# Cross-attention and mixture-of-experts kernel: experts' weights loaded as 112 and 15 rows, the gate from still token tiles, orders written anew

## The chip, the cores and the metric

One core of a Trainium2 chip. The metric is device microseconds (us) of one execution of the whole program, lower is better. The profile is one execution on the same chip; its times are us from the start of the span, the time from the first to the last instruction that the profiler shows.

## The reference, cut to what matters

Four batches of 512 tokens of width 128 go through a cross-attention block and then through a gated layer of experts, each with a residual.

```python
x = x + xattn(ctx, layernorm(x), mask, ...)      # 2 heads of 64; keys: 77 of ctx (masked) and the 512 tokens
h = layernorm(x)
gates = softmax(h @ Wg + bg)                     # 8 experts
top_k_gates, top_k_idx = top_k(gates, 2)
all_out = einsum('bsh,eho->bseo', h, W) + b      # every expert for every token
x = x + sum(top_k_gates * all_out[top_k_idx])
```

In the attention q and k are normalised per head (root mean square), the softmax runs over 589 keys, and the result goes through Wo.

## The kernel before, in words

There are five instruction streams: TensorE (PE), VectorE (DVE), ScalarE (ACT), GpSimd (POOL) and SyncE (SP), which issues most loads and all stores. Each of the first four works through a table at the head of the file (`TENSOR`, `VECTOR`, `SCALAR`, `GPSIMD`): a job is a name, a part and a number, and each engine does its jobs strictly in the table's order. In `TENSOR` a fourth word names the PSUM banks of the job. Semaphores tie the streams together, and a job that waits holds up everything behind it on its engine.

The attention's front is done in eight half batches (`FRONT`, units 0 to 7): `stats1`, `rstd1` and `apply1` normalise 256 tokens, `xT` transposes them, `lnT` copies them out, `qkv` multiplies, `sq`, `ssq`, `rq` and `qkn` normalise q and k, `qkT` transposes them, `qkH` and `qkL` split them into a rounded part and a rest. The context goes through `ctx_stats`, `ctx_apply`, `ctxT`, `ckv` and so on once. Then, for each batch, `score b 0` to `b 4` (four tiles of 128 keys and the 77 of the context, three rounded passes each, L981), `exp`, `value b 0` to `b 4` (L999), and the sums of the probabilities: `e01` and `e23` on POOL add tiles in pairs (L440, L447) so that `den` on PE (L1018) has less to add. `dens`, `denT`, `proj` and `x2` finish the attention.

The experts' part has one job per batch or per tile of 128 tokens. `stats2`, `rstd2` and `apply2` (L804) normalise; `l2T` transposes a batch, `l2H` and `l2L` split it. The mean is taken out of the weights in place of the tokens: `weS` on POOL (L423) subtracts the last row of each expert's weights from the other 127 rows, and the last row of the tile holds the bias, against which stands a 1 in the tokens. `weH` (ACT) and `weL` (POOL, L428) split the weights into rounded part and rest. The loads for this are issued by SP, after those of x: `We_sb` from 127 rows of W (L354), `We_last` from one row copied to 127 partitions (L355), and one row of biases (L356); `weS` waits for all three (L422). `Wg`, the gate's weights, come the same way with 8 columns (L350, L351) and are subtracted in `wgS`.

The gate: `gate` on PE (L1062) holds the gate's weights still, 32 columns wide, and streams 128 tokens of `l2H` and of `l2L` as fp32, four tiles stacked in one bank; ACT copies the bank out (`gs`, L618), `gateT` transposes it (L1071), and DVE reads the logits from PSUM (`logits`, `mark`, `top`), ACT taking the exponentials (`gexp`). `low` and `high` are the first and last four experts of a tile, three rounded matmuls of 512 columns each (L1082 to L1084). The low half is weighted by ACT (`scale`, L636) and summed by POOL (`pair`, L473, L474); the high half by DVE (`sum`, L871, eight instructions for two tiles); `res` on POOL (L481) adds both and SP stores two tiles.

Of the code the change touches the tables, the loads in the SP block, `weS`, `wgS`, `weH`, `gate` and `logits`; `gs` and `gateT` go. What decides the order around it:

```python
GPSIMD = """ ... rq 2 0   e01 0 0   e23 0 0   rq 4 0
    rq 5 0   weS 0 0   e01 1 0   e23 1 0   xbo 2 0   wgS 0 0   rstd2 0 0   rq 6 0 ...
```

Of the kernel before, what the change touches and what calls it, by code (L numbers as in the profile page):

```python
# [5 lines left out]
ALU = mybir.AluOpType  # L6
# [21 lines left out]
    weights 0 0 0   weights2 0 0 1   xT 0 0 0   xT 1 0 2   qkv 0 0 45   ctxT 0 0 0   qkv 1 0 23   xT 3 0 0   ckv 0 0 67  # L28
    qkv 3 0 01   qkT 0 0 4   xT 2 0 5   qkT 1 0 2   maskT 0 0 3   qkv 2 0 45   ckT 0 0 3   score 0 0 67   score 0 1 01
    score 0 2 23   qkT 3 0 6   value 0 0 7   score 0 3 01   value 0 1 -   score 0 4 23   value 0 2 -   xT 4 0 0  # L30
    xT 7 0 1   value 0 3 -   xT 5 0 1   value 0 4 -   qkT 2 0 0   qkv 4 0 23   qkv 5 0 45   score 1 3 01   xT 6 0 6
    den 0 0 7   score 1 0 01   proj 0 0 67   score 1 1 23   denT 0 0 0   value 1 0 1   score 1 2 45   value 1 1 -
    score 1 4 23   value 1 2 -   qkT 5 0 0   value 1 3 -   qkT 4 0 2   value 1 4 -   qkv 6 0 45   score 2 3 01
    score 2 0 23   den 1 0 6   qkv 7 0 01   score 2 1 67   score 2 2 23   qkT 6 0 4   value 2 0 5   score 2 4 67
    value 2 1 -   l2T 0 0 4   qkT 7 0 0   proj 1 0 12   value 2 2 -   denT 1 0 3   gate 0 0 0   value 2 3 -
    score 3 0 67   value 2 4 -   score 3 3 01   den 2 0 4   proj 2 0 52   score 3 1 67   denT 2 0 3   value 3 0 4
    score 3 2 01   l2T 1 0 6   gateT 0 0 7   value 3 1 -   score 3 4 23   value 3 2 -   gate 1 0 5   value 3 3 -
    gateT 1 0 5   low 0 3 6   value 3 4 -   den 3 0 7   proj 3 0 01   denT 3 0 7   high 0 0 2   low 0 2 3   high 0 1 6
    low 0 0 4   low 0 1 5   high 0 2 3   high 0 3 7   l2T 2 0 4   low 1 3 2   low 1 2 5   gate 2 0 4   low 1 1 2
    gateT 2 0 4   low 1 0 6   high 1 3 3   high 1 1 5   high 1 2 7   high 1 0 6   l2T 3 0 2   low 2 2 4   gate 3 0 7  # L40
    low 2 3 0   low 2 1 1   gateT 3 0 4   low 2 0 7   high 2 1 5   high 2 2 0   high 2 3 6   high 2 0 4   low 3 2 7
    low 3 3 1   high 3 2 0   high 3 3 2   low 3 0 1   low 3 1 3   high 3 1 4   high 3 0 5
# [1077 lines left out]
```

## Time and profile before

| | us |
|---|---|
| median of the two timed runs | 140.63 (139.19 and 142.07) |
| the profiled execution's own time | 139.26 |
| its span, first to last instruction | 137.5 |
| PE busy | 104.7 (76% of the span) |
| DVE, POOL busy | 81.9 each (60%) |
| ACT busy | 68.0 (49%) |

The profiled execution is 1.37 us below the median and at the faster run; 1.76 us of its time lie outside the span. A busy time says how long an engine had something in it, and an idle stretch on an engine is put down to what released it. Matmuls are pipelined, so the duration of a row can be longer than the step from it to the next. x4 or x16 in a row counts instructions that the view merged.

### The profile page before, as it was taken

Reading aid. Unit: us, or ns where it says so; the run is one execution under the profiler, and the core shown is the slowest. Engines: PE = TensorE matmul, PEld = TensorE weight load, DVE = VectorE, ACT = ScalarE, POOL = GpSimd, SP = SyncE. Lnnn points to the kernel's source line nnn. Section 1 sums busy time; section 2 is a strip of 40 time slices with the busy share of each in tenths; the row PEclk is TensorE's granted clock in tenths of the full one; section 3 lists DMA queues with packets and bytes.
Section 4 is the critical chain, followed back from the end, with each engine's and each line's share of the span. In section 5 each row is a group of like instructions: output and inputs, shape, how many; then the busy total and the mean of one; then the engine's idle time right before and its main releaser. Section 6 shows DMA issues by size and latency. Waiting matters only on the chain.

```text
span 137.5 us, 2250 instructions
## 1 busy us (share of the span) xinstructions
PE 104.7 (76%) x651; PEld 57.7 (42%) x651; DVE 81.9 (60%) x334; ACT 68.0 (49%) x153; POOL 81.9 (60%) x92
## 2 busy tenths in 40 slices
PE   0575996999999999000039999999999998499940
PEld 0242564733555335000024553454348865277720
DVE  0636599984454527000003546699696999999980
ACT  2241366878777466000004983465435876186640
POOL 2632869989973000004999593279920898629993
PEclk9999999999999999855556999999999999999997
DMA  3454000000000000000000000000000002011121
GB/s 124 93 115 154 12 22 24 22 22 27 24 22 22 22 27 22 22 22 12 0 0 0 0 5 0 0 0 7 0 0 0 0 7 76 0 41 37 39 76 38
DMA packets 6600, 3.90 MB, mean 28 GB/s; under 512 B 2252, under 2 KB 6204, under 8 KB 6589
## 3 DMA queue, kind: packets, MB, share of 16 engines
q1 hardware_dynamic: 5757, 3.40, 8.4%
q10 hardware_dynamic: 832, 0.36, 1.0%
q8 instruction: 5, 0.08, 0.3%
q14 instruction: 6, 0.05, 0.1%
HBM read 2.71 MB, written 1.05 MB: 27 GB/s over the span
## 4 chain that ended last, share of the span: by engine, by line
PE 39%; issue 21%; POOL 14%; DVE 13%; SPq 5%; ACT 3%; DMA 2%; POOLq 1%; ACTq 0%; DVEq 0%
PE PS L999 11%; PE PS L981 8%; PE PS L933 6%; PE PS L1018 4%; POOL pair L473 4%; DVE part L871 3%; POOL rqk L406 2%; DMA mask<-in_mask_BxS_bk_dram 2%; PE PS L1039 2%; DVE l L804 2%; POOL low L474 2%; POOL e L440 2%; SPq L340 2%; POOL e L447 2%; PE PS L944 2%
## 5 line engine op out<-in xcount | busy, mean ns | idle before, releaser
L636 ACT ACTIVATE scaled<-PS,w 128x128 f32<-128x128 f32 x64 | 17.9, 382 | 7.2 <-PE PS L1084 4.3
L804 DVE TENSOR_SCALAR l<-x,mv,rstd 128x127 f32<-128x127 f32 x16 | 8.5, 593 | 20.3 <-POOL rstd L460 20.3
L586 ACT ACTIVATE probs<-PS,shift 128x1024 f32<-128x1024 f32 x16 | 17.7, 1117 | 4.8 <-PE PS L981 4.2
L1018 PE MATMUL PS<-e,ones 128*32 128x256 f32 x64 | 5.1, 447 | 16.1 <-POOL e L447 16.1
L999 PE MATMUL PS<-probs,V_sb 128*64 128x512 f32 x64 | 17.3, 618 | 0.0
L473 POOL TENSOR_TENSOR pair<-scaled 128x512 f32<-128x512 f32 x8 | 10.4, 1295 | 10.2 <-ACT scaled L636 9.5
L933 PE MATMUL PS<-WT,lnT 128*128 128x384 f32 x32 | 15.1, 608 | 1.0 <-ACT lnT L515 0.9
L423 POOL TENSOR_TENSOR We_sb<-We_sb,We_last 127x1024 f32<-127x1024 f32 x1 | 2.3, 2340 | 21.3 <-DMA We_sb<-in_L_ffn_b_dram 21.3
L406 POOL TENSOR_TENSOR rqk<-msq,half 128x8 f32<-128x8 f32 x8 | 13.3, 1661 | 0.7
L1082 PE MATMUL PS<-WeH,l2H 128*128 128x512 f32 x32 | 13.6, 425 | 0.1
L1083 PE MATMUL PS<-WeL,l2H 128*128 128x512 f32 x32 | 12.7, 396 | 0.0
L1084 PE MATMUL PS<-WeH,l2L 128*128 128x512 f32 x32 | 12.7, 396 | 0.0
L596 ACT COPY den_sb<-PS 128x256 f32<-128x256 f32 x4 | 1.5, 372 | 20.1 <-PE PS L1018 20.1
L440 POOL TENSOR_TENSOR e<-probs,probs 128x1024 f32<-128x1024 f32 x4 | 9.5, 2365 | 1.1 <-ACT probs L586 1.1
L1018 PEld LDWEIGHTS PS<-e,ones 128*32 128x32 f32 x64 | 1.9, 121 | 18.8 <-issue 18.3
L933 PEld LDWEIGHTS PS<-WT,lnT 128*128 128x128 f32 x32 | 6.9, 234 | 6.4 <-issue 3.1
L447 POOL TENSOR_TENSOR e<-probs,probs 128x1024 f32<-128x1024 f32 x4 | 9.4, 2359 | 0.0
L871 DVE SCALAR_TENSOR_TENSOR part<-PS,w,part 128x128 f32<-128x128 f32 x32 | 8.9, 339 | 0.0
L728 DVE SCALAR_TENSOR_TENSOR QL<-PS,gain,QH 128x256 fp32r<-128x256 f32 x8 | 3.9, 482 | 7.8 <-ACT KH L542 7.8
L716 DVE TENSOR_TENSOR qkn<-PS,rqk 128x512 f32<-128x512 f32 x8 | 5.5, 689 | 4.9 <-POOL rqk L406 4.8
L523 ACT ACTIVATE qksq<-PS 128x512 f32<-128x512 f32 x8 | 4.8, 600 | 6.1 <-PE PS L933 6.0
L981 PE MATMUL PS<-QH,KH 64*128 64x512 f32 x32 | 7.5, 467 | 0.0
(131 smaller groups left out, 235.9 us busy)
## 6 DMA issues: line engine op xcount, KB each, us to landing
out_dram<-x SPq DMA_DIRECT2D x8, 128.0 KB, 1.7
x_sb<-in_x_dram SPq DMA_DIRECT2D x3, 256.0 KB, 3.5
We_sb<-in_L_ffn_W_dram SPq DMA_DIRECT2D x1, 508.0 KB
We_last<-in_L_ffn_W_dram SPq DMA_DIRECT2D x1, 508.0 KB
x_sb<-in_x_dram SPq DMA_DIRECT2D x2, 128.0 KB, 2.6
Wlkv_sb<-in_L_xattn_Wlkv_dram ACTq DMA_DIRECT2D x1, 128.0 KB, 2.9
ctx_sb<-in_ctx_dram SPq DMA_DIRECT2D x1, 115.5 KB
Wkv_sb<-in_L_xattn_Wkv_dram ACTq DMA_DIRECT2D x1, 96.0 KB, 3.6
```

The lines of the kernel that those rows point to most:

```text
L406: pool.tensor_tensor(rqk[:, b, a:e], msq[:, b, a:e], half[:, 0:2 * H * (e - a)].rearrange("p (t h) -> p t h", h=2 * H), ALU.pow).then_inc( ...
L473: step(pool.tensor_tensor(pair[:], s[:, :, 0:EH // 2], s[:, :, EH // 2:EH], ALU.add))
L586: act.activation(probs[p % 2][n][:], ps[:], ACT.Exp, bias=shift[:, 0:1], scale=1.0).then_inc(probs_made, 1)
L636: last = act.activation(scaled[k][:, n % 2, e], ps[:, e], ACT.Copy, scale=w[:, m, e:e + 1])
L871: last = dve.scalar_tensor_tensor(dst, bank("high", p, 2 * n + i)[:, e * C:(e + 1) * C], w[:, b * T + t, EH + e:EH + e + 1], src, ALU.mult ...
L933: last = pe.matmul(both("qkv", p, 0)[:, t - a, 0:3 * C], lnT[:, b % 2, t * P:(t + 1) * P], WT[:], start=True, stop=True)
L981: last = pe.matmul(both("score", p, n)[0:P if n < T else M, h], k, queries[r, p % 2], start=(step == 0), stop=(step == 2))
L999: last = pe.matmul(bank("value", p, 0)[h * D:(h + 1) * D, :], v, pr, start=(n == 0), stop=(n == KT - 1))
L1018: last = pe.matmul(bank("den", p, 0)[r, 0:c], ones[0:rows], src[0:rows, h, g * c:(g + 1) * c], start=(i == 0), stop=(i == len(sources) - 1))
L1082: pe.matmul(dst, lH, rH, start=True, stop=False)
L1083: pe.matmul(dst, lH, rL, start=False, stop=False)
L1084: pe.matmul(dst, lL, rH, start=False, stop=True).then_inc(done, 1)
```

## The change

The experts' weights are loaded in two pieces, 112 rows and 15, and the copied row goes to 128 partitions; so do the gate's weights and their copied row. The subtractions still take 127 rows. The gate holds a token tile still and streams 16 columns of the gate's weights, which `wgsplit` on DVE has split into a rounded part and a rest; three passes for each of four token tiles. The logits then lie with tokens on partitions, so that the copy and the transpose go, and DVE reads them from the gate's own bank. All four tables are written anew.

```diff
-    rq 5 0   weS 0 0   e01 1 0   e23 1 0   xbo 2 0   wgS 0 0   rstd2 0 0   rq 6 0   rq 7 0   e01 2 0   e23 2 0
+    ctx_rk 0 0   rq 3 0   rq 2 0   wgS 0 0   rstd1 5 0   xbo 0 0   rstd1 7 0   e01 0 0   rstd1 6 0   e23 0 0   weS 0 0
+    rq 4 0   rq 5 0   e01 1 0   xbo 1 0   e23 1 0   rq 7 0   rq 6 0   rstd2 0 0   e01 2 0   xbo 3 0   e23 2 0
...
-    GW = 32
+    GW = 16
...
-        We_last = sb("We_last", [P - 1, E, C])
+        We_last = sb("We_last", [P, E, C])
...
+        WgH = sb("WgH", [P, GW], F32R)
+        WgL = sb("WgL", [P, GW], F32R)
...
-            "gate": lambda p, n: (gs_made, after("act", "gs", p)),
-            "gateT": lambda p, n: (marks_made, after("dve", "mark", p)),
+            "gate": lambda p, n: (marks_made, after("dve", "mark", p)),
...
-            sp.dma_start(Wg_sb[:], Wg[0:P - 1]).then_inc(Wg_in, 16)
-            sp.dma_start(Wg_last[:], Wg[P - 1:P].to_broadcast([P - 1, E])).then_inc(Wg_in, 16)
+            sp.dma_start(Wg_sb[:], Wg).then_inc(Wg_in, 16)
+            sp.dma_start(Wg_last[:], Wg[P - 1:P].to_broadcast([P, E])).then_inc(Wg_in, 16)
...
-            sp.dma_start(We_sb[0:P - 1], We[:, 0:P - 1].rearrange("e h o -> h e o")).then_inc(We_in, 16)
-            sp.dma_start(We_last[:], We[:, P - 1:P].rearrange("e h o -> h e o").to_broadcast([P - 1, E, C])).then_inc(We_in, 16)
+            for r in (slice(0, P - 16), slice(P - 16, P - 1)):
+                sp.dma_start(We_sb[r], We[:, r].rearrange("e h o -> h e o")).then_inc(We_in, 16)
+            sp.dma_start(We_last[:], We[:, P - 1:P].rearrange("e h o -> h e o").to_broadcast([P, E, C])).then_inc(We_in, 16)
...
-                pool.wait_ge(We_in, 48)
+                pool.wait_ge(We_in, 64)
...
-            def gs_(p, n):
-                act.copy(gsb[0:(e - a) * GW, p], bank("gate", p, 0)[0:(e - a) * GW, 0:P]).then_inc(gs_made, 1)
...
+            def wgsplit_(p, n):
+                dve.wait_ge(WgS_made, 1)
+                dve.wait_ge(Wg_zeroed, 2)
+                dve.wait_ge(bg_in, 16)
+                dve.tensor_copy(WgH[:], WgS[:]).then_inc(WgH_made, 1)
+                dve.wait_ge(WgH_made, 1)
+                dve.tensor_tensor(WgL[:], WgS[:], WgH[:].bitcast(F32), ALU.subtract).then_inc(WgL_made, 1)
...
-                for i, tokens in enumerate((l2H, l2L)):
-                    for t in range(a, e):
-                        last = pe.matmul(bank("gate", p, 0)[(t - a) * GW:(t - a + 1) * GW, 0:P], WgS[:],
-                                         tokens[:, b % 2, t * P:(t + 1) * P].bitcast(F32), start=(i == 0), stop=(i == 1))
+                for t in range(a, e):
+                    for i, (tokens, W) in enumerate(((l2H, WgH), (l2H, WgL), (l2L, WgH))):
+                        last = pe.matmul(bank("gate", p, 0)[:, (t - a) * GW:(t - a + 1) * GW],
+                                         tokens[:, b % 2, t * P:(t + 1) * P], W[:], start=(i == 0), stop=(i == 2))
...
-                pe.transpose(bank("gateT", p, 0)[:, r], gsb[r, p], ident[r, r]).then_inc(gateT_done, 1)
```

POOL, from the second sum of batch 0 to those of batch 1, in the kernel before (probs1 is batch 1; L405 and L406 together are one `rq`):

```order
L447 TENSOR_TENSOR e23<-probs0_2,probs0_3 128x1024
L405 TENSOR_SCALAR msq<-ssq 128x8
L406 TENSOR_TENSOR rqk<-msq,half 128x8
L405 TENSOR_SCALAR msq<-ssq 128x8
L406 TENSOR_TENSOR rqk<-msq,half 128x8
L423 TENSOR_TENSOR We_sb<-We_sb,We_last 127x1024
L440 TENSOR_TENSOR e01_1<-probs1_0,probs1_1 128x1024
L447 TENSOR_TENSOR e23<-probs1_2,probs1_3 128x1024
```

The same place in the changed kernel:

```order
L447 TENSOR_TENSOR e23<-probs0_2,probs0_3 128x1024
L423 TENSOR_TENSOR We_sb<-We_sb,We_last 127x1024
L405 TENSOR_SCALAR msq<-ssq 128x8
L406 TENSOR_TENSOR rqk<-msq,half 128x8
L405 TENSOR_SCALAR msq<-ssq 128x8
L406 TENSOR_TENSOR rqk<-msq,half 128x8
L440 TENSOR_TENSOR e01_1<-probs1_0,probs1_1 128x1024
L453 TENSOR_TENSOR x_sb<-x_sb,bo_b 128x512
L447 TENSOR_TENSOR e23<-probs1_2,probs1_3 128x1024
```

`weS` (L423) has moved ahead of `rq 4` and `rq 5`; the sums of batch 1 stand behind all three in both kernels.

DVE near the start, in the kernel before (stat and mv are the statistics of the second batch's first tokens to be read, cxh the normalised context, maskf the context's mask):

```order
L700 TENSOR_SCALAR xh<-x_sb,mv,rstd 128x128 x4
L661 SCALAR_TENSOR_TENSOR gain<-qk_cols 128x1
L674 CAST maskf<-mask 4x77
L688 BN_STATS stat<-x_sb 128x6 x2
L691 BN_AGGR mv<-stat 128x2 x2
L745 TENSOR_SCALAR cxh<-ctx_sb,cmv,crstd 77x96 x4
```

The same place in the changed kernel:

```order
L704 TENSOR_SCALAR xh<-x_sb,mv,rstd 128x128 x2
L656 SCALAR_TENSOR_TENSOR gain<-qk_cols 128x1
L692 BN_STATS stat<-x_sb 128x6 x2
L695 BN_AGGR mv<-stat 128x2 x2
L749 TENSOR_SCALAR cxh<-ctx_sb,cmv,crstd 77x96 x4
```

The mask's conversion has left this place; it now stands behind `apply1 4`, 25 rows later. Half of the four normalising instructions has moved ahead of the context's statistics.

DVE around the end of the last batch's attention, in the kernel before (l is `apply2 2`, esm to w are `top 1`, rden to x are `x2 3`, part and acc are `sum`):

```order
L804 TENSOR_SCALAR l<-x,mv,rstd 128x127 x4
L845 TENSOR_REDUCE esm<-eg 128x4
L847 SCALAR_TENSOR_TENSOR ew<-marked,eg 128x32
L849 RECIPROCAL erc<-esm 128x4
L850 TENSOR_TENSOR w<-ew,erc 128x32
L775 RECIPROCAL rden<-PS 128x4 x2
L779 SCALAR_TENSOR_TENSOR x2a<-PS,rden,x_sb 128x128 x4
L783 SCALAR_TENSOR_TENSOR x<-PS,rden,x2a 128x128 x4
L871 SCALAR_TENSOR_TENSOR part<-PS,w,x 128x128 x2
```

The same place in the changed kernel:

```order
L875 SCALAR_TENSOR_TENSOR part<-PS,w,x 128x128 x2
L875 SCALAR_TENSOR_TENSOR part<-PS,w,part 128x128 x4
L875 SCALAR_TENSOR_TENSOR acc<-PS,w,part 128x128 x2
L849 TENSOR_REDUCE esm<-eg 128x4
L851 SCALAR_TENSOR_TENSOR ew<-marked,eg 128x32
L853 RECIPROCAL erc<-esm 128x4
L854 TENSOR_TENSOR w<-ew,erc 128x32
L808 TENSOR_SCALAR l<-x,mv,rstd 128x127 x4
L779 RECIPROCAL rden<-PS 128x4 x2
L783 SCALAR_TENSOR_TENSOR x2a<-PS,rden,x_sb 128x128 x4
L787 SCALAR_TENSOR_TENSOR x<-PS,rden,x2a 128x128 x4
```

One of the eight sums, that of tiles 2 and 3 of batch 0, has moved ahead of the last `x2`; PE accordingly does `high 0 2` and `high 0 3` ahead of `den 3`, and `low 0 3` behind it.

## Rows read from the trace of the kernel before

**Rows 1.** The page's part 2: the span in 40 slices, busy tenths and granted clock.
```profile
PE   0575996999999999000039999999999998499940
PEclk9999999999999999855556999999999999999997
```

**Rows 2.** The waits: engine, line, for whom; us in total, times, longest.
```profile
POOL We_sb L423 <- DMA We_sb<-in_L_ffn_b_dram: 21.3, 1, 21.3
```

**Rows 3.** Timelines of SP, DVE, POOL and PE: start, us, engine, line, operation, [idle before].
```profile
6.62 0.43 SPq L343 DMA_DIRECT2D x_sb<-in_x_dram  x1
...
11.34 0.19 DVE L674 CAST maskf<-mask 4x77 f32<-4x77 uint8 x1 [3.34 <-DMA mask<-in_mask_BxS_bk_dram]
...
13.75 22.77 SPq L355 DMA_DIRECT2D We_last<-in_L_ffn_W_dram  x1
36.57 23.85 SPq L356 DMA_DIRECT2D We_sb<-in_L_ffn_b_dram  x1
...
40.76 1.66 POOL L406 TENSOR_TENSOR rqk<-msq,half 128x8 f32<-128x8 f32 x1
63.74 2.34 POOL L423 TENSOR_TENSOR We_sb<-We_sb,We_last 127x1024 f32<-127x1024 f32 x1 [21.32 <-DMA We_sb<-in_L_ffn_b_dram]
66.04 2.34 POOL L440 TENSOR_TENSOR e<-probs,probs 128x1024 f32<-128x1024 f32 x1
...
70.93 1.08 PE L1018 MATMUL PS<-e,ones 128*32 128x256 f32 x8 [16.13 <-POOL e L447]
```

**Rows 4.** Windows: start:end, length, busy (x) of PE PEld DVE ACT POOL, clock, DMA share, GB/s.
```profile
58.00:60.00 2.00, 0.00 (x0) 0.00 (x0) 0.00 (x0) 0.00 (x0) 0.00 (x0) 0.50 0.07 22
...
70.90:74.50 3.60, 3.57 (x26) 1.70 (x27) 1.01 (x4) 0.73 (x2) 3.27 (x6) 0.50 0.00 0
...
104.00:134.30 30.30, 25.55 (x136) 18.56 (x134) 29.03 (x124) 18.35 (x67) 22.09 (x25) 1.00 0.09 31
...
9.00:12.00 3.00, 2.80 (x4) 1.05 (x4) 0.62 (x4) 0.87 (x3) 0.00 (x0) 1.00 0.65 201
```

**Rows 5.** DMA issues: tile, engine, operation, size, median us to landing.
```profile
x_sb<-in_x_dram SPq DMA_DIRECT2D x3, 256.0 KB, 3.5
```

**Rows 6.** The gate: chain pieces (start, us), weight loads on the timeline, and a group of loads.
```profile
84.18 0.57 PE PS L1062 x16
...
99.21 0.26 PE PS L1071
...
77.16 0.42 PEld L944 LDWEIGHTS PS<-ident,qkn 128*128 128x128 f32 x4 [0.36 <-issue]
...
81.64 0.97 PEld L1039 LDWEIGHTS PS<-WoT,oT 64*128 64x128 f32 x16 [0.17 <-issue]
...
L1082 PEld LDWEIGHTS PS<-WeH,l2H 128*128 128x128 f32 x32 | 6.1, 190 | 2.6 <-ACT scaled L636 0.5 <-DVE acc L871 0.4 <-DVE marked L836 0.3
```

**Rows 7.** The last part: chain pieces (a matmul, one sum), the last residual, and L804 (min/median/max).
```profile
99.47 0.23 PE PS L1082
...
106.83 1.55 DVE part L871 x6
108.38 0.52 DVE acc L871 x2
...
134.64 0.72 POOL L481 TENSOR_TENSOR x<-low,acc 128x256 f32<-128x256 f32 x1
...
L804 DVE TENSOR_SCALAR l<-x,mv,rstd x16: 331/337/2390, 73.5 to 115.6; 128x127 f32<-128x127 f32 x16
```

**Rows 8.** PE's jobs about `qkT 4`: its timeline row, and chain pieces of equal jobs.
```profile
50.06 0.66 PE L944 MATMUL PS<-ident,qkn 128*128 128x128 f32 x4
...
32.63 1.01 PE PS L999 x4
33.64 0.37 PE PS L924 x2
...
81.71 1.09 PE PS L1039 x16
```

More of the change, by code:

```diff
@@ L27 @@
 TENSOR = """
[L28 to L42, printed above, removed]
+    weights 0 0 0   xT 0 0 1   qkv 0 0 01   xT 1 0 2   weights2 0 0 3   ctxT 0 0 4   qkv 1 0 67   ckv 0 0 23   xT 2 0 4
@@ new lines @@
+    xT 3 0 5   qkT 0 0 4   qkv 3 0 01   qkv 2 0 67   qkT 1 0 5   score 0 0 45   score 0 1 23   score 0 2 01   ckT 0 0 4
+    value 0 0 5   qkT 3 0 2   value 0 1 -   maskT 0 0 3   score 0 3 01   qkT 2 0 6   value 0 2 -   xT 5 0 3   xT 4 0 4
+    score 0 4 01   value 0 3 -   xT 7 0 4   score 1 0 23   value 0 4 -   score 1 1 01   qkv 4 0 23   score 1 3 67
+    qkv 5 0 01   value 1 0 4   score 1 2 67   den 0 0 5   value 1 1 -   score 1 4 23   qkT 4 0 5   value 1 2 -
+    qkT 5 0 0   proj 0 0 12   value 1 3 -   denT 0 0 3   value 1 4 -   xT 6 0 0   qkv 7 0 67   score 2 2 45   qkv 6 0 01
@@ new lines @@
+    den 1 0 2   score 2 0 45   score 2 1 23   proj 1 0 67   value 2 0 4   denT 1 0 5   score 2 3 23   score 2 4 01
+    value 2 1 -   qkT 6 0 2   value 2 2 -   qkT 7 0 3   value 2 3 -   l2T 0 0 2   value 2 4 -   score 3 0 01   den 2 0 3
+    score 3 1 45   gate 0 0 2   proj 2 0 36   l2T 1 0 7   denT 2 0 0   score 3 3 45   value 3 0 1   high 0 2 2
+    score 3 2 45   gate 1 0 7   value 3 1 -   score 3 4 45   value 3 2 -   high 0 3 0   value 3 3 -   value 3 4 -
+    den 3 0 3   proj 3 0 20   denT 3 0 1   low 0 2 3   low 0 3 4   high 0 1 5   low 0 1 6   high 0 0 3   low 0 0 2
@@ L61 @@
[L61 to L64 removed]
+    consts 0 0   stats1 0 0   stats1 1 0   apply1 0 0   ctx_stats 0 0   apply1 1 0   gain 0 0   stats1 2 0
@@ L65 @@
+    logits 0 0   mark 0 0   l2L 1 0   top 0 0   x2 2 0   logits 1 0   stats2 2 0   mark 1 0   sum 0 1   top 1 0
+    apply2 2 0   x2 3 0   stats2 3 0   sum 0 0   l2L 2 0   sum 1 1   logits 2 0   mark 2 0   apply2 3 0   top 2 0
+    sum 1 0   l2L 3 0   sum 2 1   logits 3 0   mark 3 0   top 3 0   sum 2 0   sum 3 1   sum 3 0
 """
 GPSIMD = """
-    ident 0 0   rstd1 0 0   blanks 0 0   rstd1 1 0   ctx_rstd 0 0   rstd1 3 0   rstd1 2 0   rq 0 0   rq 1 0   ctx_rk 0 0
-    rq 3 0   xbo 1 0   xbo 0 0   rstd1 6 0   rstd1 7 0   rstd1 4 0   rstd1 5 0   rq 2 0   e01 0 0   e23 0 0   rq 4 0
@@ L73 @@
+    rq 4 0   rq 5 0   e01 1 0   xbo 1 0   e23 1 0   rq 7 0   rq 6 0   rstd2 0 0   e01 2 0   xbo 3 0   e23 2 0
+    rstd2 1 0   weL 0 0   xbo 2 0   e01 3 0   e23 3 0   rstd2 2 0   pair 0 1   res 0 1   pair 0 0   rstd2 3 0   pair 1 1
+    res 0 0   pair 1 0   res 1 1   res 1 0   pair 2 0   pair 2 1   res 2 1   res 2 0   pair 3 0   pair 3 1   res 3 0
+    res 3 1
 """
@@ L1086, in _ @@
             does = dict(weights=weights_, weights2=weights2_, maskT=maskT_, xT=xT_, qkv=qkv_, qkT=qkT_, ctxT=ctxT_, ckv=ckv_, ckT=ckT_,
-                        score=score_, value=value_, den=den_, denT=denT_, proj=proj_, l2T=l2T_, gate=gate_, gateT=gateT_,
+                        score=score_, value=value_, den=den_, denT=denT_, proj=proj_, l2T=l2T_, gate=gate_,
                         low=lambda p, n: experts("low", p, n, 0, low_done),
```

79 lines of the change are left out of this document (33 added, 46 removed).

## The prediction

> **What bounds the kernel now.** I read the slices first. The reader is to see TensorE (PE) at nine or ten tenths nearly all the way, and in the middle four slices of nothing, with the granted clock falling to 0.5 in them and staying low one slice longer [rows 1]. So the kernel is a PE program with one hole. The list of waits has at its head GpSimd (POOL), idle 21.3 us once, for the experts' weights [rows 2]. The timelines give the order: POOL ended `rq 5` at 40.76 + 1.66 = 42.42, its next job was `weS`, and that could begin only at 63.74; the sums of batch 1, needed by `den 1` on PE, stood behind it in POOL's order. PE came to `den 1` at 54.8 and, after 16.13 us of waiting for the sum `e23`, went on at 70.93 [rows 3].
>
> Why the weights came so late is the next question. SyncE (SP) issued both big loads by 13.75 us, and its queue was then full: the issue of `We_last` lasted 22.77 us, that of the biases 23.85 us [rows 3]. Meanwhile the DMA engines moved 22 GB/s at a share of 0.07, about one engine of sixteen; between 9 and 12 us the loads of x ran at 201 GB/s and a share of 0.65 [rows 4]. Two loads of 508 KB (127 rows of eight times 512 bytes) are 1.04 MB, and at 22 GB/s that is 47 us; from 14 us on this gives 61, and the trace has 63.7. So each 127-row load went through one engine, whereas loads of 128 rows and 256 KB land 3.5 us after their issue [rows 5]. The number of rows, not of bytes, is what differs.
>
> **The change part by part**, against the profiled execution's own 139.26 us (span 137.5, and 1.76 outside it; 1.4 below the median of the runs shown).
>
> *The loads.* By the 128-row case, 1.04 MB at 201 GB/s is 5.2 us, with 3.5 us to land at most beside it. Issued from about 12 us, the weights are there by about 21 us. `weS` now stands two `rq` jobs earlier in POOL's order, but no earlier than some 35 us (42.4 less two such jobs is 39, and a little more for what else has moved; an estimate), so the cover is 14 us. Bounds: if the 15-row piece went through one engine it would need 60 KB at 22 GB/s, 2.8 us; if `We_last` alone did, 24 us, and `weS` would start about 40. Both are inside the cover or just at its edge, so the term hangs on this little. The Trainium skill, page "DMA: Bandwidth & Descriptors", section on why a DMA increments its semaphore by 16, says that a load issued from SP is split over the largest number of engines, up to 16, that divides the slowest dimension on both sides: one engine for 127 rows, which the trace's share of 0.07 agrees with, and 16 and 15 engines for the pieces here, which no row shows yet. By that rule the landing would be the 21 us above, by the one-engine bound for the small piece 24; the sum is the same.
>
> With the weights there, POOL goes through `weS`, `rq 4`, `rq 5`, `e01 1`, `e23 1` without the 21.3 us. `weS` (2.34 us) now lies in front of `rq 4` and delays it by at most that, while PE wants its product in `qkT 4` only several jobs later. From 42.4 us the sums of batch 1 need some 6 us (twice 2.34 and the addition between them, an estimate), so they end near 49, and PE came to `den 1` at 54.8. What is late next is nothing that I can see in this stretch. Term: -16.1, bounds -12 (a wait of 4 us in its place) to -16.1.
>
> *The clock.* From 70.9 to 74.5 us PE was busy 3.57 of 3.60 us at a granted clock of 0.50, the 1.2 GHz level, after it had stood idle; at full clock the same work takes half [rows 4]. Without the hole there is no reason for the fall. Term: -1.8, bounds 0 to -1.8.
>
> *The mask.* DVE stood 3.34 us at the start for the mask's load, until 11.34 [rows 3]. It moves away; the next job needs the second batch of x, issued at 6.62 and landing 3.5 us later, at about 10.1 [rows 3, 5]. `cxh`, for which PE waited, comes 1.2 us sooner. Term: -1.2, bounds 0 and -3.3.
>
> *The gate.* Out goes per batch 0.57 us of sixteen small matmuls and 0.26 us of transpose on PE, 0.83 [rows 6]; the copy on ACT goes too, where there is room (ACT is busy half of the span). In come twelve matmuls of 16 columns, each with a load of a 128x128 token tile. No row has that form. Bounds from loads: sixteen half-height loads in 0.97 us, 0.06 each, gives 0.7; a load of a rounded tile lasts 190 ns by itself, which gives 2.3. I take the middle row, four 128x128 fp32 loads in 0.42 us, 0.105 each: 1.26, hence +0.43 per batch [rows 6]. The first two gates lie where PE is full: +0.9 (bounds -0.3 to +2.9). The last two lie in the last part, where DVE is full (below): 0. The wait from gate to logits gets shorter by copy and transpose; DVE had other work in it, so I count nothing. `wgsplit` adds two small instructions on DVE, in a stretch where DVE has room: 0. Reading the logits in PSUM is as before.
>
> *The last part.* From 104 us DVE is busy 29.03 of 30.30 us while PE is not full [rows 4]: DVE sets the end. One of its eight sums, 1.55 + 0.52 = 2.07 us, moves ahead of the last `x2`, into a stretch where DVE has room: -2.1 [rows 7]. PE pays with two `high` jobs ahead of `den 3` for one `low`: one job of three matmuls, 0.23 us each, +0.7. At the very end two residuals stand behind the last sum in place of one: 0.72 less what overlapped, +0.5 [rows 7]. Together -0.9.
>
> Sum: -16.1 - 1.8 - 1.2 + 0.9 - 0.9 = -19.1, and 139.26 - 19.1 = 120.2 us.
>
> **The rivals.**
>
> *More than that.* PE is idle outside the hole too, at the start and from 104 us on. If the new orders use this (the whole 3.3 us of the mask's wait come back, and the last `apply2` is not blocked, 2.05 us, as below), the time is 120.2 - 2.1 - 2.05 = about 116. For it: the orders are new throughout. Against it: what stands in the way at the start is x itself, by rows 3 and 5.
>
> *POOL and DVE in each other's way.* `apply2` (L804) takes 331 ns an instruction, but up to 2390 ns where POOL works at the same time [rows 7], about 2.05 us more for such a job. During the hole POOL did its sums and `weS` while DVE stood still; closed, all that lies beside DVE's work. If two further jobs are hit on the path, 120.2 + 4.1 = 124.3. For it: the spread in that row. Against it: only rare instructions are hit, and DVE has room outside the last part. The Trainium skill, page "SBUF — State Buffer", section "SBUF: two separate sides", states the rule: VectorE in its two-port modes and GpSimd share a port pair, and who starts first keeps it for the whole instruction. The trace agrees with that as far as the 2390 ns go.
>
> *The split doesn't spread the load.* Then the weights still land at 63.74, and now `rq 4` and `rq 5` wait behind `weS`: it ends at 66.1, and `rq 4` and the normalisation after it (1.66 us and two shorter ones, an estimate of 2.5) let `qkT 4` begin at 68.6. The new order lets PE reach `qkT 4` without two `value` jobs, `proj 0` and three transposes that stood ahead of it at 50.06: 2.02 + 1.09 + 2 x 0.37 + 0.66 = 4.5 us less [rows 8]. So PE stops at 45.6, goes on 2.3 us sooner than at 70.93, but with 4.5 + (54.8 - 50.06) = 9.2 us more to do: +6.9, less the 1.2 of the other terms: 144.9, slower. It decides from a landing later than about 41 us, where `rq 4` would make PE wait. For it: no row shows 112 or 15 rows. Against it: every 128-row load in the trace.
>
> **How the numbers follow.** Forecast 120.2 (its own range 117 to 123.5): 0.68. More: 0.15. In each other's way: 0.12. No spread: 0.03. The 0.02 left is for several waits that together eat the gain, to within 2% of before; about 2% is what a measurement of this kernel can tell from no change. All but the last two are faster by far more than that: faster 0.95, same 0.02, slower 0.03. All terms at their good ends give about 114, at their bad ends about 130; with a tenth left out on either side the range is 115.5 to 125.5.
>
> **What would show it right or wrong.** Right: `weS` in its place without a wait, near 36 us; DMA near 200 GB/s about 12 to 18 us and then nothing until the stores; no slice of PE under seven tenths between 15 and 85 us, and a granted clock of 1.00 there; a gate's twelve matmuls in 0.7 to 2.3 us; seven sums behind the last `x2`, and DVE full to the end. Wrong: a wait of over 2 us on PE for POOL, or an `issue` of 20 us on SP (the loads are not spread), or DVE idle in the last part, for then something else sets the end.

## The result, and the profile after

The changed kernel takes 129.65 us (median of 11 runs, 128.74 to 132.71) against 141.39 us for the kernel before (10 runs, 138.90 to 142.07). The ratio is 0.932, 95% interval 0.929 to 0.935: faster, by half of the 19 us that were forecast, and above the range. In some executions of either kernel the clock is lower (the kernel before then takes 141 to 142 us, otherwise about 139.0); the ratios, the times of the experiments (medians, with their range) and the rows are of the others alone, and the profile of the changed kernel shown here is that of `e1_after_again` (129.68 us, span 127.9).

The slices answer to [rows 1]: the hole of four slices is gone, and there is a new one of one slice, at 74 to 77 us, with two slices of a lower clock behind it. The transfer rate is over 200 GB/s in two slices and near nothing from the eighth until the stores. Two more slices lie under seven tenths behind the start: 19 to 22 us, where PE waits for the first `score`, and 64 to 67 us, ahead of `l2T 0`.

```profile
PE   0469994999999999999969908999999999599800
...
PEclk9999999999999999999999995599999999999995
...
GB/s 111 122 96 204 213 76 31 0 5 0 3 0 0 3 5 0 0 0 0 5 0 0 3 0 0 5 0 0 0 0 0 46 3 41 44 41 0 82 0 82
```

The waits of the changed kernel answer to [rows 2]. POOL's 21.3 us for the weights are not among them. PE waits for DVE instead: 3.5 us at line 1053 (`l2T`) for `apply2` at line 808, and 1.8 us at line 985 (the first `score`) for `KL`.

```profile
PE PS L1053 <- DVE l L808: 3.5, 1, 3.5
...
PE PS L985 <- DVE KL L734: 1.8, 1, 1.8
```

The timelines of SP, POOL and PE answer to [rows 3]. The loads of 112 and 15 rows are issued in 0.95 us, that of the last row in 0.40, with no issue of 20 us. `weS` runs in its place at 33.96 without a wait, and `den 1` (line 1022) at 54.02 without one.

```profile
11.00 0.95 SPq L354 DMA_DIRECT2D We_sb<-in_L_ffn_W_dram  x2
11.99 0.40 SPq L355 DMA_DIRECT2D We_last<-in_L_ffn_W_dram  x1
...
33.96 2.37 POOL L423 TENSOR_TENSOR We_sb<-We_sb,We_last 127x1024 f32<-127x1024 f32 x1
...
54.02 1.07 PE L1022 MATMUL PS<-e,ones 128*32 128x256 f32 x16
```

Now the new hole, on the timelines of DVE, POOL and PE. `apply2 1` is four instructions of 0.33 us. It began at 70.79, as POOL ended `rstd2 1`, and took 6.15 us. POOL had three jobs in a row behind `rstd2 1`: `weL`, `xbo 2` and `e01 3`. The two rows of the kernel before stand last: there `apply2 0` took 1.11 us and `apply2 1`, beside `weL` alone, already 3.16, and PE did not stand for it.

```profile
70.79 6.15 DVE L808 TENSOR_SCALAR l<-x,mv,rstd 128x127 f32<-128x127 f32 x4 [1.42 <-POOL rstd L460]
...
70.72 2.36 POOL L428 TENSOR_TENSOR WeL<-We_sb,WeH 128x1024 fp32r<-128x1024 f32 x1
73.03 1.27 POOL L453 TENSOR_TENSOR x_sb<-x_sb,bo_b 128x512 f32<-128x512 f32 x1
74.26 2.34 POOL L440 TENSOR_TENSOR e<-probs,probs 128x1024 f32<-128x1024 f32 x1
...
77.08 1.09 PE L1053 MATMUL PS<-ident,l 128*128 128x128 f32 x4 [3.50 <-DVE l L808]
...
73.49 1.11 DVE L804 TENSOR_SCALAR l<-x,mv,rstd 128x127 f32<-128x127 f32 x4 [18.91 <-POOL rstd L460]
89.67 3.16 DVE L804 TENSOR_SCALAR l<-x,mv,rstd 128x127 f32<-128x127 f32 x4 [1.42 <-POOL rstd L460]
```

In narrow windows of the same timeline the first of its instructions took 2.38 us, the second and the third 3.60 together:

```profile
70.79 2.38 DVE L808 TENSOR_SCALAR l<-x,mv,rstd 128x127 f32<-128x127 f32 x1 [1.42 <-POOL rstd L460]
...
73.08 3.60 DVE L808 TENSOR_SCALAR l<-x,mv,rstd 128x127 f32<-128x127 f32 x2
```

Within 0.1 us the first ends as `weL` does (73.08), the second as `xbo 2` does (74.30), the third as `e01 3` does (76.60), and the fourth takes its 0.33. Each of these three POOL jobs holds one instruction. In the new order PE has `l2T 1` right behind `gate 0` and `proj 2`, and so it stood.

The windows answer to [rows 4]: the stall, the clock after it, and the last part from the end of the last `x2`.

```profile
73.60:77.08 3.48, 0.00 (x0) 0.03 (x1) 3.48 (x6) 0.00 (x0) 3.00 (x2) 0.89 0.00 0
77.08:83.50 6.42, 6.42 (x21) 3.15 (x21) 4.71 (x28) 1.83 (x3) 0.00 (x0) 0.53 0.01 3
...
97.11:127.90 30.79, 22.21 (x111) 17.66 (x109) 25.87 (x106) 16.74 (x61) 23.09 (x26) 0.94 0.10 35
```

In 6.42 us at 0.53 PE did 3.4 us of work, so the clock cost 3.0 us. In the kernel before the last part, from the end of the last `x2` (106.83) to the end (137.50), lasted 30.67 us with eight sums in it; here it lasts 30.79 with seven.

In the gate the twelve matmuls follow each other by 0.11 us, and each takes 0.26, as these two show, which answer to [rows 6]:

```profile
71.12 0.26 PE L1064 MATMUL PS<-WgL,l2H 128*128 128x16 f32 x1
...
72.23 0.26 PE L1064 MATMUL PS<-WgH,l2L 128*128 128x16 f32 x1
```

For [rows 7], in the last part: `apply2 3` is hit here as it was before (3.17 us there), and small instructions of 32 columns, which take 0.18 or 0.19 us elsewhere, are held up to 1.21 us (up to 0.69 in the kernel before). Behind the last sum (end 123.25) stand two residuals of POOL, which end at 125.76.

```profile
104.39 2.47 DVE L808 TENSOR_SCALAR l<-x,mv,rstd 128x127 f32<-128x127 f32 x4
...
106.88 1.17 DVE L851 SCALAR_TENSOR_TENSOR ew<-marked,eg 128x32 f32<-128x32 f32 x1
...
115.78 1.21 DVE L854 TENSOR_TENSOR w<-ew,erc 128x32 f32<-128x32 f32 x1
...
122.65 0.60 DVE L875 SCALAR_TENSOR_TENSOR acc<-PS,w,part 128x128 f32<-128x128 f32 x2
...
124.36 1.40 POOL L481 TENSOR_TENSOR x<-low,acc 128x256 f32<-128x256 f32 x2
```

### The profile page after: what moved, and what is told of

Its sections match the earlier page's. It is cut to its first block and busy times, and to the rows that moved or that the text cites. A ratio compares the mean times of both kernels' runs of the same rounds, so it can differ in the third digit from the quotient of the medians.

```text
span 130.5 us, 2204 instructions
## 1 busy us (share of the span) xinstructions
PE 108.2 (83%) x631; PEld 63.3 (49%) x631; DVE 92.6 (71%) x336; ACT 67.1 (51%) x149; POOL 82.0 (63%) x92
## 5 line engine op out<-in xcount | busy, mean ns | idle before, releaser
L1003 PE MATMUL PS<-probs,V_sb 128*64 128x512 f32 x64 | 18.1, 646 | 0.0
L937 PE MATMUL PS<-WT,lnT 128*128 128x384 f32 x32 | 13.9, 569 | 1.1 <-ACT WT L499 1.1
L808 DVE TENSOR_SCALAR l<-x,mv,rstd 128x127 f32<-128x127 f32 x16 | 13.1, 877 | 1.4 <-POOL rstd L460 1.4
L406 POOL TENSOR_TENSOR rqk<-msq,half 128x8 f32<-128x8 f32 x8 | 13.3, 1661 | 0.7
L711 DVE TENSOR_REDUCE ssq<-qksq 128x8 f32<-128x512 f32 x8 | 5.4, 680 | 10.8 <-ACT qksq L523 10.8
L985 PE MATMUL PS<-QH,KH 64*128 64x512 f32 x32 | 8.4, 510 | 2.1 <-DVE KL L734 2.1
L1077 PEld LDWEIGHTS PS<-WeH,l2H 128*128 128x128 f32 x32 | 6.0, 188 | 5.6 <-issue 2.2
L405 POOL TENSOR_SCALAR msq<-ssq 128x8 f32<-128x8 f32 x8 | 2.1, 259 | 10.6 <-DVE ssq L711 10.4
L704 DVE TENSOR_SCALAR xh<-x_sb,mv,rstd 128x128 f32<-128x128 f32 x16 | 7.7, 522 | 0.5 <-POOL rstd L399 0.5
L481 POOL TENSOR_TENSOR x<-low,acc 128x256 f32<-128x256 f32 x8 | 5.8, 735 | 2.3 <-DVE acc L875 2.2
L985 PE MATMUL PS<-QH,KL 64*128 64x512 f32 x32 | 7.2, 434 | 0.0
```

What stands on the lines that cost most here:

```text
L406: pool.tensor_tensor(rqk[:, b, a:e], msq[:, b, a:e], half[:, 0:2 * H * (e - a)].rearrange("p (t h) -> p t h", h=2 * H), ALU.pow).then_inc( ...
L808: last = dve.tensor_scalar(l2[:, b % 2, t, 0:C - 1], x2[:, b, t, 0:C - 1], mv2[:, b, t, 0:1], rstd2[:, b, t:t + 1], ALU.subtract, ALU.mult)
L937: last = pe.matmul(both("qkv", p, 0)[:, t - a, 0:3 * C], lnT[:, b % 2, t * P:(t + 1) * P], WT[:], start=True, stop=True)
L985: last = pe.matmul(both("score", p, n)[0:P if n < T else M, h], k, queries[r, p % 2], start=(step == 0), stop=(step == 2))
L1003: last = pe.matmul(bank("value", p, 0)[h * D:(h + 1) * D, :], v, pr, start=(n == 0), stop=(n == KT - 1))
L1077: pe.matmul(dst, lH, rH, start=True, stop=False)
```

## The experiments

The question was where 9.5 us of the forecast gain went. Theory A: into the place above. Theory B: into the last part, which keeps DVE's pace.

**e1, the changed kernel again.**

> The changed kernel unaltered, for an undisturbed profile. Theory A (a new hole behind gate 0): PE stands about 3.5 us before l2T 1 while apply2 1 runs for 6 us beside POOL's weL, and then works at a granted clock of 0.50 for some 6 us; time 127 to 130 us, ratio 0.932. Theory B (the last part keeps DVE's pace, whatever stands before it): the stretch from the last x2 to the end is 33 us or more, as in the kernel before. Both can hold together; this run gives the sizes of the two.

129.68 us (128.37 to 129.87), ratio 0.920 (0.906 to 0.934). The rows above are its. Theory A's sizes are there: 3.5 us of stall and 3.0 of clock. The last part is no shorter than before, but its 30.79 us are not theory B's 33.

**e2, the loads alone.** In the kernel before, its own orders and gate:

```diff
-            sp.dma_start(We_sb[0:P - 1], We[:, 0:P - 1]...)
+            for r in (slice(0, P - 16), slice(P - 16, P - 1)):
+                sp.dma_start(We_sb[r], We[:, r]...)
```

(and `We_last` to 128 partitions, `We_in` 64.)

> The kernel before with the load of the experts' weights alone changed (112 and 15 rows, the last row to 128 partitions); old orders, old gate. Theory A (the loads give all of 16 to 18 us, and the new orders or the new gate take some 9 back): weS starts at 42.4 without a wait, den 1 waits on PE for less than 4 us, time 121 to 125 us, below the changed kernel. Theory B (what is gained in the middle runs into DVE and POOL, which are late next in any order): 127 to 131 us, with new waits of 5 us or more of PE on DVE or POOL.

122.95 us (122.77 to 123.05), ratio 0.875 (0.864 to 0.885): below the changed kernel by 6.7 us. `apply2 1` was hit here too, by `weL`, but in the old order PE had `proj 2`, `score 3 1` and more ahead of `l2T 1` and did not stand for it. The slices, four rows of DVE (`apply2 0` and `apply2 1`, the last `x2`, `apply2 3`), POOL's row beside `apply2 0`, and the windows of the last part and of the low clock in it:

```profile
PE   0458698799999999999999999999999974998920
...
PEclk9999999999999999999999999999999998699996
...
54.98 1.11 DVE L805 TENSOR_SCALAR l<-x,mv,rstd 128x127 f32<-128x127 f32 x4 [0.39 <-POOL rstd L461]
...
55.45 1.66 POOL L407 TENSOR_TENSOR rqk<-msq,half 128x8 f32<-128x8 f32 x1
...
71.75 3.16 DVE L805 TENSOR_SCALAR l<-x,mv,rstd 128x127 f32<-128x127 f32 x4 [1.42 <-POOL rstd L461]
...
87.79 1.13 DVE L784 SCALAR_TENSOR_TENSOR x<-PS,rden,x2a 128x128 f32<-128x128 f32 x4
...
95.37 3.16 DVE L805 TENSOR_SCALAR l<-x,mv,rstd 128x127 f32<-128x127 f32 x4
...
88.92:121.20 32.28, 23.96 (x124) 17.41 (x122) 27.15 (x114) 17.16 (x62) 23.05 (x26) 0.91 0.10 34
...
102.09:106.00 3.91, 3.91 (x25) 2.93 (x26) 2.64 (x12) 2.44 (x9) 0.17 (x1) 0.58 0.11 36
```

The last `x2` ends at 88.92, in the kernel before at 106.83, where its first sum behind it begins [rows 7]: 17.9 us less, which is the prediction's 16.1 + 1.8. At the end of the program 16.1 of them are left, as the last part is 1.6 us longer than before: behind a wait of 1.74 us PE ran 3.91 us at a clock of 0.58, which lost it 1.6. In the kernel before it waited 1.75 us at the same job, and the clock held; why it fell here stays open. Theory B falls for the middle. So what the changed kernel does beyond these loads costs 6.7 us. And the hole's end alone made no hit worse: the four `apply2` took 1.11, 3.16, 1.10 and 3.16 us here, and 1.11, 3.16, 1.10 and 3.17 in the kernel before.

**e3, POOL's order.**

```diff
-    rstd2 1 0   weL 0 0   xbo 2 0   e01 3 0   e23 3 0
+    weL 0 0   xbo 2 0   rstd2 1 0   e01 3 0   e23 3 0
```

> The changed kernel with two jobs moved in POOL's order: weL and xbo 2 stand ahead of rstd2 1, where POOL stood idle for 4.65 us, in place of behind it. Nothing else changes. Theory A (apply2 1 is slow because weL works beside it on POOL, and PE stops for it): apply2 1 takes 1.1 to 2.5 us in place of 6.15, PE waits less than 1.5 us before l2T 1, the clock does not fall there, time 122.5 to 125.5 us (3.5 us of wait and some 3 us of half clock less). Theory B (the end is set by DVE and POOL in the last part): PE comes earlier to the experts, but the end stays within 1 us of the changed kernel, 127 to 130.

129.61 us (129.42 and 129.80), ratio 0.922 (0.906 to 0.939): no gain, against theory A's 122.5 to 125.5 and inside theory B's range. `apply2 1` did come down to 1.11 us, but `weL` and `xbo 2` now ran beside `apply2 0`, and PE stood for that one (line 1053; DVE's `KL` is the job behind it):

```profile
62.34 6.36 DVE L808 TENSOR_SCALAR l<-x,mv,rstd 128x127 f32<-128x127 f32 x4
...
74.09 1.11 DVE L808 TENSOR_SCALAR l<-x,mv,rstd 128x127 f32<-128x127 f32 x4 [1.42 <-POOL rstd L460]
...
69.48 0.66 PE L1053 MATMUL PS<-ident,l 128*128 128x128 f32 x4 [4.03 <-DVE KL L734]
```

The stall goes with the POOL jobs, which speaks for theory A; my remedy only moved it.

**e4, PE's order.**

```diff
-    proj 2 0 36   l2T 1 0 7   denT 2 0 0   score 3 3 45   value 3 0 1   high 0 2 2
+    proj 2 0 36   denT 2 0 0   score 3 3 45   value 3 0 1   l2T 1 0 7   high 0 2 2
```

> The changed kernel with one job moved in PE's order: l2T 1 stands behind denT 2, score 3 3 and value 3 0 in place of ahead of them, so that PE has about 2.5 us of other work while apply2 1 runs; POOL and DVE keep their orders. Theory A: the wait before l2T 1 falls from 3.5 us to about 1, the clock falls less or not, time 124 to 127 us; less is gained than by POOL's order, since l2T 1 itself comes no earlier. Theory B: within 1 us of the changed kernel.

128.93 us (128.54 to 130.36), ratio 0.919 (0.907 to 0.932): about 1 us, a miss. The stall fell to 1.24 us and the clock held there; the last `x2` ended at 93.31, 3.8 us sooner. But the last part was then 33.5 us long, not 30.8: after 1.66 us of waiting for `scale` PE's clock fell, `gate 3` ran at half speed (steps of 0.21 us, not 0.11), and DVE stood for its logits. In e1 PE waited as long at that place and the clock held; why it fell here stays open.

```profile
77.15 0.63 PE L1053 MATMUL PS<-ident,l 128*128 128x128 f32 x4 [1.24 <-DVE l L808]
...
110.68 0.36 PE L1064 MATMUL PS<-WgH,l2L 128*128 128x16 f32 x1
...
111.08 0.39 DVE L828 MAX8 top<-PS 128x8 f32<-128x8 f32 x4 [1.29 <-PE PS L1064]
```

**e5, the old loads in the changed kernel** (e2's lines turned back).

> The changed kernel with its new orders and new gate, but the experts' weights loaded as in the kernel before (127 rows in one piece, the last row to 127 partitions). The prediction's third rival (no spread) put this at 144.9 us: weS waits until about 64 us, and rq 4 and qkT 4 stand behind it, so that PE stops at about 46 us. If the new orders alone were worth something it is below 139; if they rest wholly on the weights being there, it is 142 us or more. DMA near 22 GB/s until about 60 us would show again that 127 rows go through one engine.

155.00 us (2 runs), ratio 1.116 (1.111 to 1.121). The new orders need the weights: PE stood 21.0 us for `qkn`, which waits for `rq`, and the transfer rate was 22 GB/s again. The third rival had the cause right and the place by one job: PE stopped at `score 1 4`, just ahead of `qkT 4`, for banks that `qkn 4` frees. Its 144.9 was 10 us too low. Part of that is what the forecast left out too, as the hole at `apply2 1` is in this trace; the rest was not split.

```profile
PE PS L984 <- DVE qkn L719: 21.0, 1, 21.0
...
PE PS L1052 <- DVE l L807: 3.5, 1, 3.5
...
GB/s 138 56 196 54 24 22 22 26 22 24 22 22 22 22 22 22 4 2 0 4 0 0 0 4 0 2 0 0 4 0 0 0 0 38 36 36 34 34 34 68
```

**e6, loads and new gate in the old orders.** `gate` stands where `gateT` stood, without `gs`.

> The kernel before with the new loads and the new gate, in the old orders (the jobs gs and gateT taken out, gate put where gateT stood, wgsplit behind stats2 0). Against the loads alone (122.95 us) this gives the new gate by itself. Theory A (the prediction's term of +0.43 us for each of the first two gates): 123 to 125 us. Theory C (the new gate takes much of the 6.5 us by which the changed kernel is behind the loads alone): 126 us or more; then the orders are not to blame.

126.42 us (126.17 and 126.66), ratio 0.911 (0.905 to 0.916). That is theory C's range, but it doesn't give the gate by itself: the gate's weights come as 128 rows here, unlike in e2; `gate 3` waited 1.5 us for a bank, which my placing had brought about; and PE stood 1.6 us for `apply2 1`, which took 5.28 us beside `weL` and `e01 3`. So the old order is no safeguard either. Repeated as e10.

```profile
PE PS L1052 <- DVE l L807: 1.6, 1, 1.6
PE PS L1063 <- ACT scaled L630: 1.5, 1, 1.5
```

**e7, POOL waits for `apply2`.** In `rstd2_` of the changed kernel:

```diff
                 pool.tensor_tensor(rstd2[:, b, a:e], ..., ALU.pow).then_inc(rstd2_made, 1)
+                pool.wait_ge(l2_made, after("dve", "apply2", p))
```

> The changed kernel in its own orders, with one wait more: on POOL, after rstd2 of a batch, until apply2 of that batch has ended on DVE, so that no POOL job runs beside apply2. Theory A (POOL's work beside it is what makes apply2 slow): apply2 takes 1.1 to 1.3 us in all four batches, in place of up to 6.15; PE does not wait before l2T 1, the clock stays whole there; 122.5 to 125.5 us. Theory B (the end is set in the last part whatever comes before): 127 to 130, with the time given back after the last x2. Theory D (it is PE's order, with l2T 1 too early, not POOL): apply2 is fast and PE still waits over 2 us before l2T 1.

124.05 us (123.35 and 124.75), ratio 0.894 (0.881 to 0.906). All sixteen instructions of `apply2` took 0.34 us, and PE did not stand before `l2T 1`. This is theory A's mechanism, and it settles what made them slow. In place of the old stall was a smaller one: POOL, which had waited 4.33 us for `apply2 0`, gave `e23 2` late.

```profile
L809 DVE TENSOR_SCALAR l<-x,mv,rstd x16: 335/339/344, 62.2 to 101.3; 128x127 f32<-128x127 f32 x16
...
63.39 2.37 POOL L440 TENSOR_TENSOR e<-probs,probs 128x1024 f32<-128x1024 f32 x1 [4.33 <-DVE l L809]
...
69.55 1.94 PE L1023 MATMUL PS<-e,ones 128*32 128x256 f32 x16 [1.74 <-POOL e L447]
...
69.55:73.50 3.95, 3.95 (x31) 1.88 (x31) 1.11 (x4) 0.37 (x1) 2.64 (x3) 0.58 0.01 2
```

1.74 us of wait and 3.95 at 0.58 (1.7 lost) are 3.4 us that this wait cost.

**e8, the loads alone with POOL's wait** (e2 and e7's line).

> The kernel before with the new loads alone, and the same wait of POOL for apply2. In the loads alone apply2 1 and apply2 3 took 3.16 us each and PE waited 0.54 us for them. Theory A: all four at 1.1 to 1.3 us, time 121 to 122.7 us, since PE had other work beside the first and the last part has DVE full beside the second (2 us of DVE's work saved there). Against it: POOL's jobs come later by 1.2 us at each of the four places, and in the last part POOL is nearly full; then 123 to 124.

118.6 to 121.8 us: its runs lie too far apart for a ratio. It is below e2 throughout, and but for the slowest run below both ranges that were expected; what the wait is worth, e15 and e16 tell better.

**e9 and e15, all loads to 128 rows, with and without POOL's wait.** To e8 (e9) and to e2 (e15):

```diff
-            sp.dma_start(Wg_sb[:], Wg[0:P - 1]).then_inc(Wg_in, 16)
-            sp.dma_start(Wg_last[:], Wg[P - 1:P].to_broadcast([P - 1, E])).then_inc(Wg_in, 16)
+            sp.dma_start(Wg_sb[:], Wg).then_inc(Wg_in, 16)
+            sp.dma_start(Wg_last[:], Wg[P - 1:P].to_broadcast([P, E])).then_inc(Wg_in, 16)
```

> The kernel before with old orders and old gate, with the new loads, POOL's wait for apply2, and the gate's weights, too, loaded to 128 rows. In the run with loads and gate the issue of We began at 11.01 us in place of 12.97, the mask was there at 10.34 in place of 11.33, and the first score ran at 21.99 in place of 24.37. Theory E (that lead comes from the gate's weights loaded to 128 rows, which free the queue that the mask's load waits in, and not from the gate's matmuls): the first score near 22.0 us here too, and the time 2 us below the loads alone with POOL's wait: 116 to 118.5 us. Against it (the lead is lost again in later waits, as in the changed kernel): 118.5 to 120.7.

> The kernel before with the experts' and the gate's weights loaded to 128 rows (We in 112 and 15), nothing else: no wait on POOL, old orders, old gate. Theory E (the gate's weights' load frees the queue for the mask by 1 us): the first score 1 to 2.4 us earlier than with the loads of We alone (24.37 us) and 121 to 122.5 us. If apply2 1 and apply2 3 are hit as with the loads of We alone (3.16 us each), the time lies 2 us above the run with POOL's wait (119.0).

e9: 119.46 us (118.92 to 120.26), ratio 0.856 (0.848 to 0.864). e15: 121.16 us (121.14 to 121.67), ratio 0.875 (0.866 to 0.883). So the gate's weights at 128 rows seem to be worth about 1.8 us (e15 to e2), and the wait 1.7 (e9 to e15). Both are differences between chips, on which the kernel before took 138.3 to 139.4 us, and with the wait in both (e8 and e9) the ranges overlap. In e9 PE waited 1.1 us, not 1.74, at the job in the last part at which the clock fell in e2, and the clock held; that may be what POOL's wait is worth in the old orders. e9's time is that of the case against theory E, and the reason that theory E gave is only half shown: in e9 the first score came at 22.78 us, not 24.37, but the mask had landed hardly sooner (its cast at 11.22, before 11.34).

**e10, the new gate added to e9**, `gate 2` and `gate 3` in the bank of their `l2T`.

> The kernel of the last run with the new gate, in the old orders; gate 0 where gateT 0 stood, the other three where gate stood, gate 2 and gate 3 in the bank of their l2T, so that no gate waits for scale to free a bank. Against e9_all_loads_waits, in the same call, this gives the new gate by itself with POOL's wait in both. Theory A (the prediction's +0.43 us for each of the first two gates, nothing for the last two): 0.5 to 1.5 us above e9_all_loads_waits. Theory C (the new gate costs 3 us or more): what the run with loads and gate showed was not apply2 alone.

121.09 us (120.69 to 121.83), ratio 0.868 (0.857 to 0.880), against 119.46 of e9 on the same chip: the new gate costs 1.6 us here (0.4 to 2.9 by the two ranges), a little over what theory A allowed and under C.

**e11, both single edits in the changed kernel** (e4's order and e7's wait).

> The changed kernel with both single edits: POOL's wait for apply2, and l2T 1 behind denT 2, score 3 3 and value 3 0. Theory A: POOL's wait alone has already taken the stall away, so that the order adds nothing: 123 to 125 us, as with the wait alone. If it is under 122, l2T 1 stood too early even for a fast apply2; if over 126, the later l2T 1 delays the last part.

124.38 us (124.31 to 124.38), ratio 0.891 (0.877 to 0.905). As with the wait alone: once `apply2` is fast, `l2T 1` stands well.

**e12 and e16, the mask later, with and without POOL's wait.** To e9 (e12) and to e15 (e16):

```diff
-    gain 0 0   mask 0 0   stats1 3 0   ctx_apply 0 0   stats1 2 0   apply1 3 0   ssq 0 0
+    gain 0 0   stats1 3 0   ctx_apply 0 0   stats1 2 0   apply1 3 0   mask 0 0   ssq 0 0
```

> The kernel of e9_all_loads_waits with one DVE job moved: mask stands behind apply1 3 in place of ahead of stats1 3, as the change does in its own order. The prediction's term for this is 1.2 us (0 to 3.3). Theory A: DVE does not stand before the mask, cxh comes earlier by 0.5 to 1 us, and the time is 0.5 to 1.2 us below e9_all_loads_waits. Theory F (what is won at the start is lost again at the first score, as in the changed kernel, where PE waited 1.82 us for KL): within 0.4 us.

> The kernel of the last run with mask behind apply1 3 in DVE's order: the kernel with mask later, without POOL's wait. It tells what POOL's wait is worth when DVE and PE come earlier. Theory A (apply2 beside POOL costs some 2 us here too, through the last part): 118.5 to 120 us, against 117.0 to 118.2 with the wait. If it is equal, the wait is worth something only where PE has nothing else to do.

e12: 117.25 us (117.00 to 118.19), ratio 0.841 (0.834 to 0.848), the fastest kernel of this study, and 2.2 us below e9 where theory A had 0.5 to 1.2. e16: 119.05 us (118.70 to 119.68), ratio 0.859 (0.848 to 0.870). The mask is worth 2.1 to 2.2 us in the old orders (e16 to e15, e12 to e9), the wait about 1.8 (e12 to e16, again between chips). The slices of e12 have no hole, and the clock is whole to the end:

```profile
PE   0459995999999999999999999999999996799900
...
PEclk9999999999999999999999999999999999999998
```

**e13 and e14, POOL's wait in batch 1 alone, and in batches 1 and 3**, in the changed kernel:

```diff
+                if p in (1,):
+                    pool.wait_ge(l2_made, after("dve", "apply2", p))
```

> The changed kernel with POOL's wait for apply2 in batch 1 alone, where PE stopped. With the wait in all four batches PE stopped once in another place: 1.74 us before den 2, for e23 2, which POOL began late since it had waited for apply2 0, and 3.95 us at a clock of 0.58 after it. Theory A (the accounting: 3.5 us of stall and 3.0 us of half clock belong to apply2 1 alone): 129.7 less 6.5, 123.2 us (122.5 to 124.2), no wait of PE of over 1.1 us between 25 and 95 us, and the last part as in the changed kernel, about 30.8 us. If it stays above 126, something else takes the place of the stall.

> The same wait in batches 1 and 3. Theory A: apply2 3 takes 1.1 us in place of 2.47, and DVE is full in the last part, so 0.5 to 1.4 us less than with batch 1 alone: 121.8 to 122.7 us. Against it: POOL, which waits there while DVE ends mark 2, gives its pairs and residuals later, and the last part is as long as before: 123.2.

e13: 123.53 us (123.34 to 124.08), ratio 0.891 (0.884 to 0.899). e14: 122.66 us (122.54 to 122.87), ratio 0.884 (0.879 to 0.890). Forecast were 123.2 and 121.8 to 122.7. One wait in one batch gives back 6.1 us, so the stall and its clock are settled as the cause of about that much; batch 3 gives 0.9 more. The other signs that e13 named (no wait of PE over 1.1 us, a last part of about 30.8) are not shown here.

## Why the prediction was right or wrong

The step that failed is the one that put POOL and DVE in each other's way at nothing in the sum, since "only rare instructions are hit, and DVE has room outside the last part", and with it the step that saw no reason for a fall of the clock without the old hole. In their place PE stood 3.5 us for `apply2 1`, held by three POOL jobs, and lost 3.0 us at half clock behind it; a wait of POOL at that one place gave 6.1 us back (e13).

| | us |
|---|---|
| forecast | 120.2 |
| PE waits for `apply2 1` | +3.5 |
| half clock behind it | +3.0 |
| the mask's gain not there, other idle time at the start | +1.5 |
| the last part no shorter | +1.7 |
| sum | 129.9 |
| measured (the profiled execution of e1) | 129.7 |

The third row is the forecast 1.2 and 0.3 more of idle time (below); the fourth is a last part 0.1 longer where 1.6 less was forecast (2.1 less the 0.5). The rows are sizes read from the trace of e1; an experiment stands behind the first two alone, and in part behind the fourth (e14).

**The loads.** Right in mechanism, and in size up to the last `x2`: no wait of POOL, over 200 GB/s, `den 1` on time, and 17.9 us to the last `x2` in e2, of which 16.1 reached the end. The Trainium skill's rule (page "DMA: Bandwidth & Descriptors", the section on why a DMA increments its semaphore by 16) gives a load the largest number of engines, up to 16, that divides the slowest dimension on both sides, here the rows. These runs agree: the two slices in which the pieces of 112 and 15 rows and the copied row moved show 204 and 213 GB/s, and 127 rows again moved at 22 in e5; the piece of 15 rows by itself is not shown. That nothing was late next held for the stretch up to `den 1`. What was late next lay further on, at `apply2 1`.

**The clock.** "Without the hole there is no reason for the fall": there was another hole of 3.5 us, and 6.4 us at about half clock (0.53) behind it, more than the 3.6 of the kernel before [rows 4].

**POOL and DVE in each other's way.** The mechanism was named, priced at 124.3 and given 0.12. Three things were off. Its price per job was that of one POOL job (2.05 us); three in a row held three instructions, 5 us. It left out what a stall costs PE afterwards. And "DVE has room outside the last part" looked at DVE's share of busy time, not at what PE had to do while it waited for this one job: in the new order `l2T 1` stands where PE has nothing else, in the old one it has more ahead of it, enough for the 3.16 us of e2 and not for the 5.28 of e6. The hit was not rare chance either: two of the four `apply2` were hit in the kernel before, one of them `apply2 1`. DVE waits there for `rstd2 1` from POOL, and so POOL's next job starts beside it. Nor did the closed hole bring it, as the rival has it, for e2 has the hits of the kernel before; it grew because the new orders put `xbo 2` and `e01 3` behind `weL` without a gap. The Trainium skill (page "SBUF — State Buffer", section "SBUF: two separate sides") says that the one who starts first has the pair for its whole instruction, and the ends at 73.08, 74.30 and 76.60 us agree with that, and so do the sixteen times 0.34 us once POOL waits (e7). One row does not agree: the second instruction of `rq`, 1.66 us long with 8 columns, started at 55.45 beside `apply2 0` in e2, which yet took its 1.11 us. So not every POOL job holds DVE, and why this one does not stays open.

**The mask.** Moved alone it gave 2.2 us (e12), more than the 1.2 forecast. In the changed kernel it won something at first: `cxh` came at 9.94 us (in e2 at 12.11), and by 13 us PE had stood for 5.9 us and not 7.2. But PE then waited 1.82 us for the first score, and by 70 us it had stood for 9.0 us; in e2, where the mask was not moved, for 8.7 up to the last `x2`.

**The gate.** The step of 0.11 us and the 1.3 us for twelve were forecast (1.26). By itself the new gate cost 1.6 us (e10), against +0.9. That the last two, at "0", were not free would account for the rest; it is not shown.

**The last part.** DVE's own stretch, from the end of the last `x2` to the end of the last sum, went from 27.4 to 26.1 us, not by the 2.1 of the sum that left it: the hits in it grew by 1.4 us (`ew`, `w` and `two` of 0.16 to 0.19 us were held, up to 1.21), while 0.7 of idle time went. And behind the last sum the residuals ended 1.4 later, not 0.5: POOL was still in a `pair` when the sum ended, and began them at 124.36. In e14, where POOL waits in batch 3, 0.9 us came back.

**The range.** The bounds that the terms list give 116.9 at their good ends; "about 114" follows only if more is taken from the last part, for which no bounds stand. That the measured time lies at "about 130", the bad ends, is chance: those are a smaller gain from the loads and a dearer gate, and it came about in another way.

**What the change is worth by parts.** Against 139.0 us: the experts' weights -16.1 (e2), the gate's weights -1.8 (e15, between chips), together 121.2. The new gate and orders then bring the changed kernel to 129.7; with two waits of POOL in the same orders it is 122.7 (e14). Without them, the mask's move and POOL's wait in the old orders lead to 117.3 (e12).
